# ScalarE squares the projected context keys from their on-chip copy, and rounds the values first

## The chip, the cores and the metric

The kernel runs on one core of one Trainium2 chip. The metric is the device time of one execution in microseconds (us), first instruction to last with a small constant around it. The time before is the median of 3 runs.

## What is computed

One transformer layer on x (8 batch rows, 256 tokens, width 256), with a second input ctx of 1601 positions per row. The attention part, cut to what matters here:

```python
def _ln(x, w, b):
    mu = jnp.mean(x, axis=-1, keepdims=True)
    var = jnp.mean(jnp.square(x - mu), axis=-1, keepdims=True)
    return (x - mu) * jax.lax.rsqrt(var + EPS) * w + b

q = _ln(_fp8_linear_pertensor(ln_out, wq, ...).reshape(b, s, g, hpg, d), qln_w, qln_b)
k, v = ...                                # self keys (normed) and values, 8 groups of width 128
core = _gqa(q, k, v)                      # softmax(q k / sqrt(128)) v, 2 heads per group
qx = _ln(...)                             # a second set of queries
kvx = jnp.einsum('bsi,oi->bso', cond, w_kv_x)      # cond = ctx, 1601 positions
kx, vx = jnp.split(kvx, 2, axis=-1)
kx = _ln(kx.reshape(b, sc, g, d), kxln_w, kxln_b)  # every context key needs its own variance
xout = _gqa(qx, kx, vx)
x = x + tanh(g_xattn) * (quantised concat(core, xout) @ wproj)
```

Behind it stands a top-1 mixture of 8 experts with a shared expert. The change touches only the making of kx and vx.

## The kernel before, in words

The attention part is one software pipeline of 64 bodies: 8 batch rows times 8 groups. A body attends for its own group while it projects the keys and values of a group two ahead and turns and norms those of the next. It has 15 steps, one for each key tile: 2 tiles of self keys and 13 tiles of context keys of 128 positions (the last has 65). In each step TensorE makes the scores two tiles ahead (`scores`, L640 to L642), then the jobs of that step (table `STEP_JOBS`, L62), then multiplies probabilities with values (`pv`, L661 to L663). Numbers are carried as a high half in float16 plus a low half, so products take three matmuls. ScalarE makes the exponentials (`exp`, L769 and L770: once as float32 p_f, once as float16 p_hi). The low half p_lo is made by VectorE for even tiles (L999) and by POOL (GpSimd) for odd ones (L1159).

The jobs share two work slots in PSUM, taken in turn. A job begins on TensorE when the job before the last has released its slot. The job KVj (j from 0 to 6) projects two context tiles (KV6: the last one alone) into a slot: 12 matmuls (L571) give keys and values side by side. Then on ScalarE, in the order of the queue: raw_k, the copy of the keys (L714); for each tile one Square with its sum accumulated into k_square (L716, two instructions: the square and the read of the accumulator); v_hi, the values rounded to float16 (L717), which counts up kv_evac. VectorE waits for kv_evac, subtracts to get v_lo (L899), and that releases the slot. The other jobs that the prediction names: SP projects the self part (L558, v_hi L708), ST turns it (L578, then selfT_hi L721 and L724, selfT_lo L906 and L908; these release the slot), MX multiplies for the maxima (L591, reduced by VectorE in L921, which releases), MS the same for self keys (L596), NS and NC turn the maxima (L602, then selfT_lo L731 on ScalarE), OT and PJ handle the outputs (L608, L758, L613).

In a body the order is: ST0, ST1 (step 0), KV6 (1), MS0, KT0 (2), MX0 (3), KV0 (4), MX4, SP0 (5), MS1, KT1 (6), KV1, SP1 (7), MX1, KV2 (8), OT, MX3 (9), NS (10), KV3 (11), KV4, MX6, MX5 (12), MX2, MX7 (13), KV5, NC (14). `body_jobs` leaves out those without work and adds PJ0 and PJ1 in steps 10 and 11 of one body per row.

The sums of squares are used by VectorE in `norms`: `key_variance` (L943) turns k_square into a variance, `rsqrt` (L162 to L166) follows with one semaphore wait per instruction. The early half (tiles of KV0 to KV2) runs behind KV2 in step 8, in pieces (`SELF_CHAIN`), mixed with `bend` (L970); the late half (KV3 to KV6) runs in one piece in step 3. POOL then multiplies raw_k in place (`scale_keys`, L1137). ScalarE's L744 norms the self part (`SCALE_STEPS`, steps 12 to 14). At a body's start VectorE divides the outputs (L1008, L1009, L1012), and limits and masks them (L819, L820, L822); POOL adds and subtracts (L1105, L1109). In two bodies per row (`MAG_BODIES`) the same is done for the next row's tokens. The queue of SP carries the DMAs; each engine's order is fixed by the code.

## Time and profile before

| | |
|---|---|
| runs | 3438.91, 3430.42, 3437.55 us; median 3437.55 |
| profiled execution | 3439.83 us, its span 3438.1 us |
| TensorE (PE) busy | 2841.1 us, 83% of the span |
| VectorE (DVE) busy | 2771.0 us, 81% |
| ScalarE (ACT) busy | 2335.0 us, 68% |
| GpSimd (POOL) busy | 1301.4 us, 38% |
| L714 raw_k | x448, 165.0 us; ScalarE idle before it 582.4 us, for L571 |
| L899 v_lo | x448, 179.7 us; VectorE idle before it 224.4 us, most of it for L717 |

A busy share is the time in which an engine had an instruction running. Matmuls are pipelined, so TensorE at 83% has little idle time left inside the bodies. "Idle before, releaser" is the time in which an engine had nothing to run and the instruction elsewhere that ended it. Start times and durations of neighbouring instructions on one engine can overlap, because the next one is begun before the last has written all its results.

### The profile page before, as it was taken

Reading aid. Unit: us, or ns where it says so; the run is one execution under the profiler, and the core shown is the slowest. Engines: PE = TensorE matmul, PEld = TensorE weight load, DVE = VectorE, ACT = ScalarE, POOL = GpSimd, SP = SyncE. Lnnn points to the kernel's source line nnn. Section 1 sums busy time; section 2 is a strip of 40 time slices with the busy share of each in tenths; the row PEclk is TensorE's granted clock in tenths of the full one; section 3 lists DMA queues with packets and bytes.
Section 4 is the critical chain, followed back from the end, with each engine's and each line's share of the span. In section 5 each row is a group of like instructions: output and inputs, shape, how many; then the busy total and the mean of one; then the engine's idle time right before and its main releaser. Section 6 shows DMA issues by size and latency. Waiting matters only on the chain. (4 is left out here: it accounts for less than half of the span.)

```text
span 3438.1 us, 82240 instructions
## 1 busy us (share of the span) xinstructions
PE 2841.1 (83%) x27075; PEld 2080.8 (61%) x27075; DVE 2771.0 (81%) x7489; ACT 2335.0 (68%) x6380; POOL 1301.4 (38%) x1438
## 2 busy tenths in 40 slices
PE   0688888888888888888888888888888888888687
PEld 0466666666666666666666666666666666666354
DVE  6689987888878887888878887888878888886533
ACT  3577776777767776777767776777767777776132
POOL 3134433344433533344433433344433433444211
PEclk9899999999999999999999999999999999999898
DMA  5000001000010001000010001000010000000612
GB/s 210 32 13 15 18 28 37 13 15 28 21 34 10 18 28 37 18 10 28 21 34 15 13 28 37 18 10 28 21 34 18 15 23 24 18 18 20 194 64 80
DMA packets 83405, 115.51 MB, mean 34 GB/s; under 512 B 7329, under 2 KB 67617, under 8 KB 82209
## 3 DMA queue, kind: packets, MB, share of 16 engines
q1 hardware_dynamic: 81440, 105.86, 9.8%
q8 instruction: 238, 3.90, 0.5%
q0 software_dynamic: 1536, 4.20, 0.4%
q14 instruction: 191, 1.56, 0.1%
HBM read 83.54 MB, written 26.49 MB: 32 GB/s over the span
## 5 line engine op out<-in xcount | busy, mean ns | idle before, releaser
L1159 POOL TENSOR_TENSOR p_lo<-p_f,p_hi 128x512 f16<-128x512 f32 x448 | 555.8, 1241 | 1570.9 <-ACT p_hi L770 1569.5
L661 PE MATMUL o_ps<-v_hi,p_hi 128*128 128x129 f16 (+1 forms) x3840 | 711.1, 223 | 75.7 <-DVE p_lo L999 52.3
L663 PE MATMUL o_ps<-v_hi,p_lo 128*128 128x129 f16 (+1 forms) x3840 | 710.5, 222 | 0.0
L662 PE MATMUL o_ps<-v_lo,p_hi 128*128 128x128 f16 (+1 forms) x3840 | 708.6, 221 | 0.0
L769 ACT ACTIVATE p_f<-score 128x512 f32<-128x512 f32 (+1 forms) x960 | 577.2, 601 | 18.6 <-PE score L642 11.1
L770 ACT ACTIVATE p_hi<-score 128x512 f16<-128x512 f32 (+1 forms) x960 | 583.4, 608 | 0.0
L714 ACT ACTIVATE raw_k<-work 128x256 f32<-128x256 f32 (+1 forms) x448 | 165.0, 368 | 582.4 <-PE work L571 582.4
L571 PE MATMUL work<-wkv_hi,ctx_hi 128*128 128x256 f16 (+1 forms) x1664 | 461.7, 277 | 96.7 <-DVE selfT_lo L908 69.8
L921 DVE TENSOR_REDUCE mx<-work 128x1 f32<-128x834 f32 x512 | 509.0, 1014 | 5.2 <-PE work L591 5.1
L999 DVE TENSOR_TENSOR p_lo<-p_f,p_hi 128x512 f16<-128x512 f32 (+1 forms) x512 | 456.7, 892 | 48.3 <-ACT p_hi L770 33.4
L661 PEld LDWEIGHTS o_ps<-v_hi,p_hi 128*128 128x128 f16 (+1 forms) x3840 | 378.9, 99 | 135.5 <-DVE p_lo L999 63.6
L571 PE MATMUL work<-wkv_lo,ctx_hi 128*128 128x256 f16 (+1 forms) x1664 | 459.0, 276 | 0.0
L571 PE MATMUL work<-wkv_hi,ctx_lo 128*128 128x256 f16 (+1 forms) x1664 | 459.0, 276 | 0.0
L662 PEld LDWEIGHTS o_ps<-v_lo,p_hi 128*128 128x128 f16 (+1 forms) x3840 | 379.0, 99 | 26.0 <-issue 0.9
L663 PEld LDWEIGHTS o_ps<-v_hi,p_lo 128*128 128x128 f16 (+1 forms) x3840 | 378.9, 99 | 0.0
L640 PE MATMUL score<-selfT_hi,kxT_hi 128*128 128x512 f16 (+1 forms) x832 | 321.3, 386 | 59.9 <-ACT selfT_lo L731 39.0
L899 DVE TENSOR_TENSOR v_lo<-work,v_hi 128x256 f16<-128x256 f32 (+1 forms) x448 | 179.7, 401 | 224.4 <-ACT v_hi L717 214.6
L591 PE MATMUL work<-kxT_hi,selfT_hi 128*128 128x417 f16 x1024 | 261.8, 348 | 107.4 <-DVE v_lo L899 105.6
L641 PE MATMUL score<-selfT_lo,kxT_hi 128*128 128x512 f16 (+1 forms) x832 | 320.4, 385 | 0.0
L642 PE MATMUL score<-selfT_hi,kxT_lo 128*128 128x512 f16 (+1 forms) x832 | 319.9, 385 | 0.0
L571 PEld LDWEIGHTS work<-wkv_hi,ctx_hi 128*128 128x128 f16 (+1 forms) x1664 | 166.7, 100 | 210.2 <-DVE selfT_lo L908 98.2
L1137 POOL TENSOR_TENSOR raw_k<-raw_k,rstd 128x762 f32<-128x762 f32 (+1 forms) x128 | 200.9, 1569 | 148.8 <-DVE rstd L166 148.8
(260 smaller groups left out, 6616.5 us busy)
## 6 DMA issues: line engine op xcount, KB each, us to landing
smooth<-inv_smooth SPq DMA_DIRECT2D x64, 256.0 KB, 3.5
piece<-in_w_experts SPq DMA_DIRECT2D x64, 216.0 KB, 3.1
w_split<-piece_hi SPq DMA_DIRECT2D x64, 108.0 KB, 2.8
w_split<-piece_lo SPq DMA_DIRECT2D x64, 108.0 KB, 3.1
ctx_in<-in_ctxT SPq DMA_DIRECT2D x8, 833.0 KB, 5.1
w_stage<-in_w_self SPq DMA_DIRECT2D x8, 768.0 KB, 7.2
ctx_in<-in_ctxT SPq DMA_DIRECT2D x8, 768.0 KB, 4.4
ew_hi<-w_split SPq DMA_DIRECT2D x1, 6048.0 KB, 25.1
```

Of the source, the lines that this page charges most:

```text
L571: last = nc.tensor.matmul(o, (ctx_hi, ctx_hi, ctx_lo)[part][:, c, t * P:t * P + r], (wkv_hi, wkv_lo, wkv_hi)[part][:, c, bass.ds(wg * 2 * ...
L640: nc.tensor.matmul(o, k_hi, q_hi, start=True, stop=False)
L641: nc.tensor.matmul(o, k_hi, q_lo, start=False, stop=False)
L642: nc.tensor.matmul(o, k_lo, q_hi, start=False, stop=True).then_inc(scores_done, 1)
L661: nc.tensor.matmul(o, ph, v_hi[0:r, ap, k, :], start=first and j in (0, 3), stop=False, skip_group_check=True)
L662: nc.tensor.matmul(o[:, 0:D], ph, v_lo[0:r, ap, k, :], start=False, stop=False, skip_group_check=True)
L663: last = nc.tensor.matmul(o, pl, v_hi[0:r, ap, k, :], start=False, stop=final, skip_group_check=True)
L769: nc.scalar.activation(p_f[0:r, k % RING, :], s, ACT.Exp, scale=SCALE)
L770: nc.scalar.activation(p_hi[0:r, k % RING, :], s, ACT.Exp, scale=SCALE).then_inc(exp_done, 1)
L921: nc.vector.tensor_reduce(mx[:, j % 2, 4 + j // 2:5 + j // 2], spans, AX_XY, ALU.max).then_inc(free, 1)
L999: nc.vector.tensor_tensor(p_lo[0:r, k % RING, :], p_f[0:r, k % RING, :], p_hi[0:r, k % RING, :], ALU.subtract)\
L1159: nc.gpsimd.tensor_tensor(p_lo[0:r, m % RING, :], p_f[0:r, m % RING, :], p_hi[0:r, m % RING, :], ALU.subtract).then_inc(plo_pool, 1)
```

## The change

On ScalarE the values' rounding (v_hi) comes directly behind the copy of the keys. The squares come last and read the copy raw_k in SBUF, where before they read the slot in PSUM. The copy counts up a new semaphore, raw_k_copied, for which ScalarE waits ahead of the squares; the last square of a job counts up another, k_squared, for which VectorE waits ahead of `key_variance`. kv_evac is still counted up by v_hi.

```diff
--- before.py
+++ after.py
@@ -484,6 +484,8 @@
         ro_mag = sem("ro_mag")
         ro_sum = sem("ro_sum")
         ro_done = sem("ro_done")
+        raw_k_copied = sem("raw_k_copied")
+        k_squared = sem("k_squared")
         rq_mag = sem("rq_mag")
         rq_sum = sem("rq_sum")
         rq_done = sem("rq_done")
@@ -711,10 +713,13 @@
                     t0, n = KV_TILES[j]
                     r = rows_of(t0)
                     o = w[0:r, 0:n * 2 * D].rearrange("p (t n) -> p t n", n=2 * D)
-                    nc.scalar.activation(raw_k[0:r, t0:t0 + n, :], o[:, :, 0:D], ACT.Copy)
+                    row = self.kv_home(j)[0]
+                    nc.scalar.activation(raw_k[0:r, t0:t0 + n, :], o[:, :, 0:D], ACT.Copy).then_inc(raw_k_copied, 1)
+                    nc.scalar.activation(v_hi[0:r, vp, ST + t0:ST + t0 + n, 0:D], o[:, :, D:2 * D], ACT.Copy).then_inc(kv_evac, 1)
+                    act.wait_ge(raw_k_copied, row * len(KV_TILES) + (j + 1))
                     for t in range(t0, t0 + n):
-                        nc.scalar.activation(square[0:r, t, :], o[:, t - t0, 0:D], ACT.Square, accum_out=k_square[0:r, t:t + 1])
-                    nc.scalar.activation(v_hi[0:r, vp, ST + t0:ST + t0 + n, 0:D], o[:, :, D:2 * D], ACT.Copy).then_inc(kv_evac, 1)
+                        last = nc.scalar.activation(square[0:r, t, :], raw_k[0:r, t, :], ACT.Square, accum_out=k_square[0:r, t:t + 1])
+                    last.then_inc(k_squared, 1)
                 elif kind == "ST":
                     tokens = slice(j * P, (j + 1) * P)
                     for o, n, by in ((0, 2, 0), (3, 2, 1)):
@@ -956,6 +961,7 @@
                     dve.wait_ge(stat_step, base + 1)
                     yield from moments(nc, stats[:], D, mean[:, 0:10], None, [x[:, 0:10] for x in (st_a, st_b, st_c, st_d)],
                                        eps_w[:, 0:10], wait)
+                dve.wait_ge(k_squared, row * len(KV_TILES) + (3, len(KV_TILES))[half])
                 yield wait(self.key_variance(half))
                 for _ in rsqrt(nc, rstd[:, lo:hi], st_d[:, lo:hi], st_c[:, lo:hi], wait):
                     if after_mean:
```

## Rows read from the trace of the kernel before

**Rows 1.** who waited for whom, whole span: us in total, times, longest us

```profile
DVE v_lo L899 <- ACT v_hi L717: 214.6, 222, 4.2
...
PE work L591 <- DVE v_lo L899: 105.6, 92, 1.9
...
PE work L571 <- DVE selfT_lo L908: 69.8, 58, 1.3
...
PE o_ps L661 <- DVE p_lo L999: 52.3, 56, 2.2
...
PE score L640 <- ACT selfT_lo L731: 39.0, 57, 1.4
...
PE work L558 <- DVE v_lo L899: 33.4, 56, 1.1
...
PE work L613 <- DVE mx L921: 11.0, 7, 1.6
```

**Rows 2.** timeline, KV2 to pv: start us, us, engine, line, ... [idle before <-releaser]

```profile
1286.79 0.38 ACT L714 ACTIVATE raw_k<-work 128x256 f32<-128x256 f32 x1 [0.99 <-PE work L571]
...
1287.07 0.27 ACT L716 ACTIVATE square<-work 128x128 bf16<-128x128 f32 x1
...
1287.57 0.39 ACT L717 ACTIVATE v_hi<-work 128x256 f16<-128x256 f32 x1
...
1287.83 0.62 ACT L769 ACTIVATE p_f<-score 128x512 f32<-128x512 f32 x1
...
1287.99 0.42 DVE L899 TENSOR_TENSOR v_lo<-work,v_hi 128x256 f16<-128x256 f32 x1 [0.89 <-ACT v_hi L717]
...
1289.40 0.17 DVE L943 TENSOR_SCALAR st_d<-k_square 128x6 f32<-128x6 f32 x1
...
1290.55 0.68 DVE L999 TENSOR_TENSOR p_lo<-p_f,p_hi 128x512 f16<-128x512 f32 x1
...
1291.29 0.23 PE L661 MATMUL o_ps<-v_hi,p_hi 128*128 128x129 f16 x1 [0.65 <-DVE p_lo L999]
```

**Rows 3.** groups by line and shape, whole span: xcount | busy us, mean ns | idle

```profile
L744 ACT ACTIVATE raw_self<-bent,norm_bias,rstd 128x127 f32<-128x127 f32 x512 | 210.5, 494 | 17.9 <-DVE norm_bias L985 17.4
...
L708 ACT ACTIVATE v_hi<-work,cols 128x128 f16<-128x128 f32 x128 | 46.6, 364 | 0.0
```

**Rows 4.** timeline, behind KV0 of another body

```profile
1513.91 0.40 ACT L717 ACTIVATE v_hi<-work 128x256 f16<-128x256 f32 x1
...
1514.87 0.42 DVE L899 TENSOR_TENSOR v_lo<-work,v_hi 128x256 f16<-128x256 f32 x1
```

**Rows 5.** timeline, behind KV2 of a body that rounds tokens

```profile
1526.60 2.13 POOL L1109 TENSOR_TENSOR rq<-q_sum,q_mag 128x1024 bf16<-128x1024 f32 x1
...
1527.95 0.81 DVE L178 TENSOR_TENSOR st_a<-stats 128x10 f32<-128x10 f32 x1
```

**Rows 6.** timeline, behind KV4 of the plain body

```profile
1298.47 0.53 PE L591 MATMUL work<-kxT_hi,selfT_hi 128*128 128x417 f16 x2 [1.37 <-DVE v_lo L899]
...
1300.46 0.69 DVE L999 TENSOR_TENSOR p_lo<-p_f,p_hi 65x512 f16<-65x512 f32 x1 [0.18 <-ACT p_hi L770]
```

**Rows 7.** timeline, from KV5 into the next body

```profile
1304.56 0.22 PE L663 MATMUL o_ps<-v_hi,p_lo 65*128 65x129 f16 x1
...
1305.26 0.17 DVE L1008 RECIPROCAL o_rinv<-o_ps 128x3 f32<-128x3 f32 x1
...
1306.74 1.38 POOL L1159 TENSOR_TENSOR p_lo<-p_f,p_hi 128x512 f16<-128x512 f32 x1 [6.56 <-ACT p_hi L770]
...
1307.14 1.26 DVE L820 TENSOR_SCALAR q_mag<-yo 128x1024 uint16<-128x1024 uint16 x1
...
1308.44 0.43 DVE L822 TENSOR_SCALAR q_mag<-q_mag 128x1024 bf16<-128x1024 bf16 x1
```

**Rows 8.** line L820: duration ns min/median/max, first and last start us

```profile
L820 DVE TENSOR_SCALAR q_mag<-yo x64: 426/1266/1269, 207.9 to 3184.6; 128x1024 uint16<-128x1024 uint16 x64
L820 DVE TENSOR_SCALAR q_mag<-rq x16: 427/428/429, 79.4 to 2726.8; 128x1024 uint16<-128x1024 uint16 x16
```

## The prediction, as it went on record before the changed kernel was run

> **What bounds the kernel now.** First the busy shares of the page: TensorE 83% of the span, the fullest engine, VectorE 81%, ScalarE 68%. A change pays only if it shortens a stretch in which TensorE is idle, or moves everything behind one. So the second view is the list of waits. [rows 1] It has two kinds of line that bear on this change. VectorE stands idle 214.6 us in 222 of the 448 projections until ScalarE has rounded the values (v_hi), and TensorE stands idle 105.6 + 33.4 us until VectorE's v_lo, which comes right behind, has released the work slot. Read by itself this looks like up to 139 us of TensorE time. The other lines (selfT_lo L908, p_lo L999, selfT_lo L731) have nothing to do with the projections' slots; whether they move hangs on what VectorE and ScalarE did before. So the third view is the timeline of one plain body, 1285.9 to 1310 us, read engine by engine; a few stretches of another body stand beside it. 0.3% is 10.3 us, about what a measurement of this kernel can tell from no change.
>
> **The direct effect.** A two-tile projection has on ScalarE raw_k at 1286.79, the first square at 1287.07 (0.28 later), v_hi at 1287.57, the exp behind it at 1287.83, and on VectorE v_lo at 1287.99. [rows 2] The two squares with their two accumulator reads fill 1287.07 to 1287.57, 0.50 us. After the change v_hi starts 0.28 behind raw_k, so it and whatever waits for it are 0.50 us earlier; in the one-tile projection (KV6) 0.25. The squares follow v_hi, so the next ScalarE instruction begins when it did before, plus what the squares got dearer.
>
> **What the squares cost from SBUF.** No square reads SBUF in the trace. Nearest rows: a square from PSUM takes 0.27 us [rows 2]; v_hi of the self part, as wide and from PSUM too but with one per-partition scale, 0.36, so such an operand costs some 0.09; L744 reads 127 columns from SBUF with two of them and takes 0.49. [rows 3] 0.27 + 2 x 0.09 = 0.45 leaves 0.04 us for the source. Bounds: 0 (the accumulator read behind it may hide it) and 0.22 (all of L744's excess). I take 0.04, because it is what the rows leave once the operands are out. For 832 squares that is 33 us of ScalarE, which is 68% busy, and only what stands on a chain counts.
> The Trainium skill ("VectorE: DVE Perf Modes", the TRN2 errata on SBUF-source operations) speaks against the change here: it says such ScalarE operations pay a fixed extra per instruction, 224 against 172 cycles, an estimate of 0.043 us at 1.2 GHz. By that rule the sum below would be 1 us worse (5 squares on the chain of each body).
>
> **The waits added.** ScalarE waits for its own raw_k. That copy takes 0.38 us, and the first square can't be issued before 0.28 + 0.26 = 0.54 us (v_hi to exp is 1287.57 to 1287.83), so the copy is over 0.16 us before the square's turn: nothing. If it did stall, the exp behind it would be late. VectorE waits for the squares ahead of L943; the whole rsqrt chain, p_lo L999 and the maxima are queued behind that. With v_hi at 1287.07 the squares end near 1288.0; L943 would come at 1288.90 (1289.40 less 0.50). That is 0.9 us of cover; for the late half (behind KV6) the squares are older. One more semaphore to test, 0 to 0.05 us per body; I take 0. No DMA moves, none is passed; the queues of SP and POOL are unchanged.
>
> **Where 0.50 us reaches TensorE.** In the order of a body:
> - KV0: v_hi starts at 1513.91 and v_lo only at 1514.87, with no idle time noted: VectorE is in its late rsqrt chain until then. [rows 4] The 33.4 us of L558 stay. 0.
> - KV1: no named wait of TensorE follows. 0.
> - KV2: VectorE is idle 0.89 before v_lo. Then it runs without a hole through the moments, L943 and bent to p_lo L999 at 1290.55, for which TensorE waits 0.65 us (L661). [rows 2] All of it comes 0.50 earlier, and 0.50 of the 0.65 goes. What comes next (KV3's slot, freed by the same VectorE chain) moves too. The wait is there 56 times. In the two bodies of a row that round tokens (MAG_BODIES, 14 times) it is worth nothing: L178 takes 0.81 us there and ends with a POOL operation that ends at 1528.73. [rows 5] 42 are left, and in 7 bodies more PJ0 (L613) waits for the same chain: 49 x 0.50 = 24.5 us.
> - KV4: here stands the largest wait, 1.37 us, and it does shrink by 0.50. But then p_lo L999 (1300.46) waits for ScalarE's exp, 0.18 idle, and that exp stands behind the squares and L744; the maximum behind p_lo frees the slot of KV5. [rows 6] That path starts at the end of KV4's matmuls and gets no shorter. TensorE would reach KV5 0.5 early and wait there: 0, with the two squares' 0.08 added.
> - KV5: TensorE waits for selfT_lo L731, which stands behind the squares as before: plus 0.08. v_lo is 0.50 earlier, though. VectorE's next, L1008 at 1305.26, then waits for pv's end (1304.56 + 0.22) and moves by some 0.42. [rows 7]
> - KV6: one square before an exp, whose p_lo feeds a POOL chain that VectorE waits for: plus 0.04.
>
> **The lock.** At the start of a body VectorE's L820 is issued at 1307.14 while POOL's p_lo L1159 runs from 1306.74 to 1308.12; L820 takes 1.26 and ends 0.28 behind it. [rows 7] Its median is 1266 ns, while the same line on other data needs 428. [rows 8] With L1008 0.42 earlier L820 is issued at 1306.72. POOL's p_lo waits for an exp behind L731, so it comes 0.08 later: 1306.82. VectorE is first by 0.10 us. Then L820 takes 0.43, POOL is held up a little (to 1308.2), and now L822 is locked until POOL is done: it ends near 1308.45 instead of 1308.87. L908 is 0.41 earlier, and TensorE's 1.2 us wait for it before KV6 (58 times) is that much shorter: 58 x 0.41 = 23.8 us.
> The Trainium skill ("SBUF — State Buffer", who interferes with whom) states that the port pair shared by the two goes for a whole instruction to whoever issues first. The trace agrees (L820's 1.26 us); by that rule the 0.10 us decides the 24 us.
>
> **The sum.** 24.5 + 23.8, less the squares on the chain, (1 + 2 + 2) x 0.04 = 0.20 per body, 12.8 us for 64: 35.5 us faster. The first two bodies, which only project, give 0 to 3 us; not counted. The profiled execution took 3439.83 (span 3438.1 and 1.7 around it) and would take 3404; it stood 2.3 above the median of the runs, 3437.55, from which I forecast 3402 us. With 0 for the source it would be 3389; with 0.22 per square (70 us) 3459, which I think unlikely, since L744's operands would have to be free.
>
> **Rivals.**
> 1. POOL gets the port first. For it: the margin is 0.10 us. Against: every term of that margin is read from rows. The start of a body then gives nothing: 24.5 - 12.8 = 12 us, 3426 us.
> 2. The gain is hidden anyway. For it: half of the v_lo already start without waiting for v_hi, and at KV4 and KV0 I find it hidden myself. Against: TensorE's 0.65 us has a named releaser. If the chain from KV2 meets another lock or an exp, what is left is about what the squares cost: 3437 us.
> 3. Slower. The mechanism is ScalarE as the releaser: the dearer squares stand before L731, before the last exp and before KV6's, 0.20 us per body, 12.8 us, 3450. It decides from the point where the two gains on VectorE together bring under 0.20 us per body. For it: the 39.0 us that TensorE waits for L731. Against: the 0.89 us before v_lo are real idle time.
> 4. More than forecast: KV4's 0.50 us are kept in some 40 bodies (in the others VectorE is late there itself; my estimate from the longer of the waits), 20 us: 3382. Against it is p_lo's wait for exp.
> That the change doesn't do what it says I exclude: the order in the code is the order on the queue.
>
> **How the numbers follow.** Forecast 0.52, lock lost 0.18, hidden 0.12, slower 0.10, more 0.08. The time is the likeliest's, 3402. The range 3382 to 3444 leaves out the slower case and about half of the last one. Faster by over 0.3% (under 3427): the forecast, the last, and just over half of the lock case, 0.70. Within: the rest of that and most of the hidden case, 0.19. Slower 0.11.
>
> **What would show it.** Right: v_lo's 214.6 us of waiting falls to some 110; L820's median falls to about 430 and L822 takes over 1 us; L661's wait for p_lo falls from 52 to under 35 and L571's for L908 from 69.8 to about 46; L591's wait for v_lo falls, while L571 gets a longer one for the maximum L921; L640's for L731 grows by 5; squares take some 0.31. Wrong: L820 still at 1.26 (rival 1), TensorE's wait for p_lo unchanged (rival 2), a square far over 0.32 (rival 3), or no longer wait for L921 at KV5 (rival 4).

## The result, and the profile after

The changed kernel took 3398.04 us (median of 3 runs, 3397.11 to 3405.08), a ratio of 0.9897 to the kernel before, with a 95% interval of 0.9867 to 0.9926. A second, longer comparison (experiment 12) gave 0.9909, 0.9893 to 0.9926. The forecast was 3402 us. The profiled execution took 3397.11 us, its span 3395.3.

Line numbers move by 2 to 6: raw_k is now L717, v_hi L718, the squares L721, L736 is the old L731, v_lo L904, selfT_lo L913, mx L926, p_lo L1005 (VectorE) and L1165 (POOL), the rounding operations L825 and L827; on TensorE L573 is the old L571, L560 the old L558, L593 L591, L642 L640, L663 L661. First the list of waits (us in total, times, longest us), against [rows 1]:

```profile
DVE v_lo L904 <- ACT v_hi L718: 103.2, 177, 3.7
PE work L593 <- DVE v_lo L904: 95.2, 88, 2.4
PE score L642 <- ACT selfT_lo L736: 43.5, 57, 1.5
PE work L573 <- DVE selfT_lo L913: 41.0, 59, 0.8
PE o_ps L663 <- DVE p_lo L1005: 40.9, 56, 2.4
PE work L560 <- DVE v_lo L904: 35.9, 56, 0.9
PE work L573 <- DVE mx L926: 21.1, 38, 2.8
```

VectorE waits half as long for v_hi as before (214.6); for the self part's v_hi (L710) it waits 73.3 us instead of 50.9. TensorE got less of that: 28.8 us at L573 for selfT_lo, 11.4 for p_lo, 10.4 at L593 for v_lo, and 4.5 more waiting for L736. The largest fall is at an instruction that no projection releases directly.

The plain body again, from KV2 to pv, as in [rows 2]:

```profile
1271.50 0.38 ACT L717 ACTIVATE raw_k<-work 128x256 f32<-128x256 f32 x1 [0.99 <-PE work L573]
1271.78 0.38 ACT L718 ACTIVATE v_hi<-work 128x256 f16<-128x256 f32 x1
1272.04 0.31 ACT L721 ACTIVATE square<-raw_k 128x128 bf16<-128x128 f32 x1
1272.19 0.43 DVE L904 TENSOR_TENSOR v_lo<-work,v_hi 128x256 f16<-128x256 f32 x1 [0.37 <-ACT v_hi L718]
...
1273.59 0.17 DVE L948 TENSOR_SCALAR st_d<-k_square 128x6 f32<-128x6 f32 x1
...
1274.75 0.68 DVE L1005 TENSOR_TENSOR p_lo<-p_f,p_hi 128x512 f16<-128x512 f32 x1
...
1275.49 0.23 PE L663 MATMUL o_ps<-v_hi,p_hi 128*128 128x129 f16 x1 [0.26 <-DVE p_lo L1005]
```

v_hi stands 0.28 us behind raw_k (0.78 before), VectorE is idle 0.37 instead of 0.89, and from raw_k to TensorE's L663 it is 3.99 us instead of 4.50: the 0.51 came through whole. The last square starts at 1272.34 and L948 at 1273.59, so the added wait of VectorE is covered. The idle time named at L663 fell by only 0.39 (0.65 to 0.26); the other 0.11 us are there before it, as L593 starts 1.58 us behind raw_k and L591 started 1.69 behind it.

And the end of the body, as in [rows 7]:

```profile
1287.98 0.38 ACT L717 ACTIVATE raw_k<-work 128x256 f32<-128x256 f32 x1 [0.36 <-PE work L573]
...
1289.10 0.18 DVE L1014 RECIPROCAL o_rinv<-o_ps 128x3 f32<-128x3 f32 x1
...
1290.99 0.43 DVE L825 TENSOR_SCALAR q_mag<-yo 128x1024 uint16<-128x1024 uint16 x1
1291.10 1.33 POOL L1165 TENSOR_TENSOR p_lo<-p_f,p_hi 128x512 f16<-128x512 f32 x1 [6.47 <-ACT p_hi L775]
1291.45 1.27 DVE L827 TENSOR_SCALAR q_mag<-q_mag 128x1024 bf16<-128x1024 bf16 x1
...
1293.75 0.30 PE L573 MATMUL work<-wkv_hi,ctx_hi 128*65 128x256 f16 x1 [0.69 <-DVE selfT_lo L913]
```

VectorE now begins L825 0.11 us ahead of POOL's p_lo (0.40 behind it before). L825 takes 0.43 instead of 1.26 us, and it is the second operation, L827, that lasts until POOL is done. Over the whole span (duration ns min/median/max):

```profile
L825 DVE TENSOR_SCALAR q_mag<-yo x64: 426/427/1269, 204.1 to 3139.9; 128x1024 uint16<-128x1024 uint16 x64
L721 ACT ACTIVATE square<-raw_k x832: 300/309/313, 102.8 to 3085.0; 128x128 bf16<-128x128 f32 x154, 65x128 bf16<-65x128 f32 x13
```

The median of L825 was 1266. A square takes 309 ns from SBUF; from PSUM it took 272 at the median.

### The profile page after: what moved, and what is told of

It reads as the page before. It is cut to its first block and busy times, and to the rows that moved or that the text cites. A ratio compares the mean times of both kernels' runs of the same rounds, so it can differ in the third digit from the quotient of the medians.

```text
span 3395.3 us, 82696 instructions
## 1 busy us (share of the span) xinstructions
PE 2835.8 (84%) x27075; PEld 2075.1 (61%) x27075; DVE 2799.1 (82%) x7489; ACT 2361.2 (70%) x6380; POOL 1298.4 (38%) x1438
## 5 line engine op out<-in xcount | busy, mean ns | idle before, releaser
L1165 POOL TENSOR_TENSOR p_lo<-p_f,p_hi 128x512 f16<-128x512 f32 x448 | 550.7, 1229 | 1553.8 <-ACT p_hi L775 1547.0
L663 PE MATMUL o_ps<-v_hi,p_hi 128*128 128x129 f16 (+1 forms) x3840 | 711.7, 223 | 63.9 <-DVE p_lo L1005 40.9
L774 ACT ACTIVATE p_f<-score 128x512 f32<-128x512 f32 (+1 forms) x960 | 570.4, 594 | 16.9 <-PE score L644 8.3
L775 ACT ACTIVATE p_hi<-score 128x512 f16<-128x512 f32 (+1 forms) x960 | 576.6, 601 | 0.0
L717 ACT ACTIVATE raw_k<-work 128x256 f32<-128x256 f32 (+1 forms) x448 | 165.0, 368 | 517.7 <-PE work L573 517.6
L573 PE MATMUL work<-wkv_hi,ctx_hi 128*128 128x256 f16 (+1 forms) x1664 | 461.1, 277 | 74.6 <-DVE selfT_lo L913 41.0
L926 DVE TENSOR_REDUCE mx<-work 128x1 f32<-128x834 f32 x512 | 509.0, 1013 | 4.0 <-PE work L593 3.7
L1005 DVE TENSOR_TENSOR p_lo<-p_f,p_hi 128x512 f16<-128x512 f32 (+1 forms) x512 | 452.7, 884 | 63.9 <-ACT p_hi L775 45.1
L573 PE MATMUL work<-wkv_lo,ctx_hi 128*128 128x256 f16 (+1 forms) x1664 | 458.4, 275 | 0.0
L573 PE MATMUL work<-wkv_hi,ctx_lo 128*128 128x256 f16 (+1 forms) x1664 | 458.2, 275 | 0.0
L663 PEld LDWEIGHTS o_ps<-v_hi,p_hi 128*128 128x128 f16 (+1 forms) x3840 | 379.4, 99 | 124.2 <-DVE p_lo L1005 52.3
L642 PE MATMUL score<-selfT_hi,kxT_hi 128*128 128x512 f16 (+1 forms) x832 | 318.0, 382 | 63.4 <-ACT selfT_lo L736 43.5
L593 PE MATMUL work<-kxT_hi,selfT_hi 128*128 128x417 f16 x1024 | 261.7, 348 | 97.1 <-DVE v_lo L904 95.2
L643 PE MATMUL score<-selfT_lo,kxT_hi 128*128 128x512 f16 (+1 forms) x832 | 317.0, 381 | 0.0
L573 PEld LDWEIGHTS work<-wkv_hi,ctx_hi 128*128 128x128 f16 (+1 forms) x1664 | 165.9, 100 | 195.3 <-DVE selfT_lo L913 70.0
L904 DVE TENSOR_TENSOR v_lo<-work,v_hi 128x256 f16<-128x256 f32 (+1 forms) x448 | 179.2, 400 | 111.8 <-ACT v_hi L718 103.2
```

The costliest lines, as they stand in the source:

```text
L573: last = nc.tensor.matmul(o, (ctx_hi, ctx_hi, ctx_lo)[part][:, c, t * P:t * P + r], (wkv_hi, wkv_lo, wkv_hi)[part][:, c, bass.ds(wg * 2 * ...
L642: nc.tensor.matmul(o, k_hi, q_hi, start=True, stop=False)
L643: nc.tensor.matmul(o, k_hi, q_lo, start=False, stop=False)
L663: nc.tensor.matmul(o, ph, v_hi[0:r, ap, k, :], start=first and j in (0, 3), stop=False, skip_group_check=True)
L774: nc.scalar.activation(p_f[0:r, k % RING, :], s, ACT.Exp, scale=SCALE)
L775: nc.scalar.activation(p_hi[0:r, k % RING, :], s, ACT.Exp, scale=SCALE).then_inc(exp_done, 1)
```

## Which part brings it: experiments 1 to 3

The order within a projection was chosen for each tile: for the tiles named, the changed order; for the others, the old one with the squares from PSUM. The kernels of experiments 1 to 4 were compared with the kernel before on one chip (3433.01 us there). Gains are told by the ratio.

```diff
+                    if j not in new:     # the old order, squares from the slot
+                        for t in range(t0, t0 + n):
+                            last = nc.scalar.activation(square[...], o[:, t - t0, 0:D], ACT.Square, accum_out=...)
+                    nc.scalar.activation(v_hi[...], ...).then_inc(kv_evac, 1)
+                    if j in new:         # the changed order, squares from raw_k
```

**Experiment 1, only KV5 changed** (new = 5).

> The changed order in KV5 alone; in the other six the squares stand ahead of v_hi and read PSUM as before. Theory A (two chains carry the gain, the start of a body and KV2 to p_lo): the start of a body keeps its gain, 58 x 0.41 = 24 us, less KV5's two dearer squares, 64 x 0.08 = 5: 3419 us, and L820's line takes some 0.5 us as in the changed kernel. Theory B (every earlier release of a slot brings its share: VectorE's idle time before v_lo is what is given back): KV5 has about a quarter of that idle time, so about 10 us: 3428.

Measured 3417.63 us, ratio 0.995 (0.9934 to 0.9967), 17 us. L573's wait for selfT_lo is 40.6 us in 58 cases, all of what the full change brings there; the wait for p_lo stays at 53.2. The first rounding operation has a mean of 506 ns (1161 before).

**Experiment 2, only KV2 changed.**

> The changed order in KV2 alone. Theory A: 49 x 0.50 = 24.5 us and no dearer square on a chain: 3413 us, TensorE's wait for p_lo at this place down by 0.4 to 0.5 in 42 bodies, L820's line still at 1.2 us. Theory B: about a quarter of the 40 us: 3428.

Measured 3417.57 us, ratio 0.9954 (0.9937 to 0.997), 16 us, not 24. L663's wait for p_lo falls to 40.9 as in the full change, and the rounding operation stays at 1069 ns. But the wait of TensorE at L593 rises:

```profile
PE work L593 <- DVE v_lo L909: 109.4, 92, 2.5
PE o_ps L663 <- DVE p_lo L1010: 40.9, 56, 2.4
```

A row has eight bodies, each of its own kind (the plain body shown above is a first one), and the trace gives the length of each, from KV6's raw_k to the next one's (us, rows 2 to 7; "or" and "once" where a kind comes in two lengths; "changed" is read from its two profiles):

| body of the row | before | only KV5 (1) | only KV2 (2) | changed | port lost (9) |
|---|---|---|---|---|---|
| 1st | 44.26 | 43.81 | 43.74 | 43.42 | 43.80 |
| 2nd | 56.0 | 54.7 | 54.0 | 53.2 to 54.6 | 54.3 |
| 3rd | 48.16 | 48.15 | 48.63 | 48.16 | 48.55 |
| 4th | 45.80 | 45.50 | 45.66 | 45.27 | 45.66 |
| 5th | 45.46 | 45.26 | 45.19 | 44.87 | 45.17 |
| 6th | 47.50 | 47.04 | 45.87, once 47.52 | 45.51 or 47.18 | 45.89 or 47.3 |
| 7th | 47.55 | 47.09, once 46.07 | 47.58 | 46.17 or 47.19 | 47.57 |
| 8th | 50.99 | 50.58, once 52.83 | 51.21 | 50.61 or 53.0 | 50.93 |

KV2's predicted step, 0.52 us, is whole in the first body alone. The fourth and fifth get 0.14 and 0.27, the third, seventh and eighth nothing or less than nothing. Read from raw_k to raw_k, the stretch from KV2 to KV3 is 0.52 us shorter in the first, second, third and fifth body and 0.38 in the fourth. The third gives it back from KV4 to KV5 (0.74 more) and from KV0 to KV1 (0.25 more), the fourth in part from KV4 to KV5 (0.23), the fifth from KV0 to KV1 (0.24). In the third, read in the full change's trace, the wait for p_lo falls by 0.40 us and L593's for KV4's v_lo grows from 1.88 to 2.34. The second and sixth give the rest of the 16 us, by steps of over 1.5 us that no part of the forecast has; TensorE's clock is in both (last section).

**Experiment 3, all but KV2 and KV5.**

> The changed order in KV0, KV1, KV3, KV4 and KV6, the order of before in KV2 and KV5. Theory A: nothing is gained, although KV4 stands ahead of TensorE's largest wait for v_lo; the squares of KV4 and KV6 cost 0.12 us per body: 3445 us, with L591's wait for v_lo smaller and the wait for the maximum before KV5 larger. Theory B: over half of the gain, 3415 or less.

Measured 3441.98 us, ratio 1.0024 (1.0014 to 1.0034), 8 us slower. The direct reading, that v_lo frees the slot and TensorE waits for the slot, is true here and worthless:

```profile
PE work L593 <- DVE v_lo L909: 87.0, 91, 1.9
PE work L573 <- DVE selfT_lo L918: 71.5, 59, 1.4
PE work L573 <- DVE mx L931: 22.3, 55, 2.8
```

L593's wait falls by 18.6 us (105.6 before), the largest fall of any kernel here, and the kernel is slower. TensorE comes to KV5 earlier and waits there for the maximum, 55 times (14 times, 15.0 us, before). These 7 us are not all of the 18.6; the plain body says it plainer: from KV4's raw_k to KV5's it is 6.96 us, against 6.93 before. The third, fifth and eighth bodies are 0.45, 0.30 and 0.24 us longer. Which of the squares or of the waits make them so the run does not say.

## What the squares cost: experiment 5

```diff
-    last = nc.scalar.activation(square[...], raw_k[0:r, t, :], ACT.Square, accum_out=...)
+    last = nc.scalar.activation(square[...], raw_k[0:r, t, :], ACT.Square, scale=cols[0:r, 31:32], accum_out=...)
```

> The changed kernel, with a scale read from a column of ones given to each square of the projected keys; nothing else differs. A scale from a column makes an activation of such a width dearer: L749 (128x127 with scale and bias from columns) starts its next 0.48 us earlier than the end of it shows, against 0.31 us for a square, so I estimate 0.05 to 0.15 us a square. Theory (the squares now lie only before ScalarE's next exponentials, and the chain from these runs through KV5's L736 and through KV4 and KV6): some 5 of a body's 13 squares count, 64 bodies, so with 0.09 us a square the time rises by 0.45 us a body, 29 us, to about 3427 us, and the wait of TensorE's L642 for L736 grows by 57 x 0.18 = 10 us from 43.5. v_lo's wait for v_hi stays at 103, since the squares stand behind v_hi. Rival (the squares are on no chain any more, ScalarE has slack behind them): within 5 us of the changed kernel's 3398 to 3402 us, and L642's wait stays within 3 us of 43.5.

Measured 3416.24 us, ratio 0.9954 (0.9937 to 0.997), some 16 us above the changed kernel (0.9909) where 29 were expected. A square takes 398 ns at the median, 89 more, and the first body 43.70 us, 0.28 more than the changed kernel's 43.42. That is three squares, not five. L643 (L642 in the changed kernel) seems to show two of them:

```profile
PE score L643 <- ACT selfT_lo L737: 54.2, 57, 1.8
```

10.7 us more in 57 cases is 0.19, two squares of KV5. But they cost nothing: TensorE's next wait, at L574 for selfT_lo, falls from 41.0 to 31.0 us, and from KV5's raw_k to KV6's matmul it is 5.78 us, 5.77 in the changed kernel. What selfT_lo hangs on there is the port (next section), and KV5's squares stand in its shadow. The three that count are KV6's one, 0.09 us from KV0's raw_k to KV1's (9.01 instead of 8.92; experiment 10 moves it away and gains 0.26 there), and KV4's two, 0.18 us from KV4's raw_k to KV5's. KV4's raw_k and the norm of the self part behind the squares, in the changed kernel and in this one, and this one's KV5:

```profile
1280.98 0.38 ACT L717 ACTIVATE raw_k<-work 128x256 f32<-128x256 f32 x1 [0.43 <-PE work L573]
1282.14 1.64 ACT L749 ACTIVATE raw_self<-bent,norm_bias,rstd 128x127 f32<-128x127 f32 x4
...
1288.91 0.38 ACT L718 ACTIVATE raw_k<-work 128x256 f32<-128x256 f32 x1 [0.24 <-PE work L574]
1290.26 1.64 ACT L750 ACTIVATE raw_self<-bent,norm_bias,rstd 128x127 f32<-128x127 f32 x4
...
1296.10 0.38 ACT L718 ACTIVATE raw_k<-work 128x256 f32<-128x256 f32 x1 [0.35 <-PE work L574]
```

The norm starts 1.35 us behind raw_k instead of 1.16, and KV5's raw_k 7.19 instead of 7.00. In this body VectorE's norm_bias, which the norm reads, is late by as much, and the two can't be told apart; in the second, sixth and eighth bodies, where the norm does not wait for it, the same stretch grows by the same 0.19 (6.96 to 7.15).

## The shared port: experiments 4, 8, 9 and 7

The port is what the prediction calls the lock: VectorE and POOL share it. Something was put on VectorE between the clamp (L824) and the first rounding operation, to have POOL come first again.

```diff
 wait(nc.vector.tensor_scalar(y, y, FP8_MAX, -FP8_MAX, ALU.min, ALU.max))
+for i in range(3): nc.vector.memset(mx[:, 1, i:i + 1], 0.0)          # experiment 4
+nc.vector.memset(idle[:], 0.0)                                       # experiment 8, 128x256 f32
+nc.vector.scalar_tensor_tensor(out=idle[:], in0=smooth[:, self.ap, 0:D], scalar=o_rinv[:, 1, 0:1], in1=smooth[...])  # 9
 wait(nc.vector.tensor_scalar(q_mag[:].bitcast(U16), y.bitcast(U16), ...))
```

**Experiment 4, three fills of one column.**

> The changed kernel with three memsets of one column on VectorE between the first and the second rounding operation of the outputs (its line 825), together over 0.15 us: more than the 0.11 us by which VectorE is ahead of POOL's p_lo there. Theory A (the lock decides): line 825 takes 1.26 us again, its successor 0.43, and the start of a body loses all it had gained: 3398 + 58 x 0.41 = 3422 us. Rival (no lock, only an earlier start): the loss is the delay itself, 58 x 0.2 = 12 us: 3410, with line 825 still near 0.5.

It did not do what it was for: the fills delayed the rounding operation by 0.03 us (0.49 behind the clamp's start instead of 0.46), less than the margin of 0.11, and it kept its mean of 499 ns. 3407.04 us, ratio 0.9912 (0.9891 to 0.9933), the changed kernel's. It says only that the margin holds 0.03.

**Experiment 8, a fill of 256 columns.**

> The changed kernel with one more operation on VectorE, a fill of an unused 128x256 tile between the clamp L824 and the first rounding operation L825 of the attention output; it delays L825 by more than the 0.11 us by which it was ahead of POOL's p_lo (columns of one element, three of them, gave only 0.03 us, and changed nothing). Theory: POOL's p_lo now comes first, the first rounding operation takes 1.0 to 1.3 us again and the second about 0.43, both end 0.4 us later than in the changed kernel, TensorE's wait at L573 for L913 rises from 41 to 60 to 70 us, and the time rises by some 20 to 26 us to 3418 to 3426 us. Rival (the gain of KV5 came from v_lo's earlier start alone; the second rounding operation ends with POOL's in either case): the first operation may lengthen but the time stays within 6 us of 3400 us.

Measured 3411.61 us, ratio 0.9939 (0.9922 to 0.9955): between the two expectations, and for a third reason. The timeline:

```profile
1297.88 0.43 DVE L825 TENSOR_SCALAR yo<-yo 128x1024 bf16<-128x1024 bf16 x1
1298.43 0.27 DVE L827 MEMSET idle<- 128x256 f32 x1
1298.45 1.54 POOL L1168 TENSOR_TENSOR p_lo<-p_f,p_hi 128x512 f16<-128x512 f32 x1 [6.47 <-ACT p_hi L776]
1298.62 0.36 DVE L828 TENSOR_SCALAR q_mag<-yo 128x1024 uint16<-128x1024 uint16 x1
1299.01 1.26 DVE L830 TENSOR_SCALAR q_mag<-q_mag 128x1024 bf16<-128x1024 bf16 x1
```

POOL began first, 0.17 us ahead of the rounding operation, and still came second: it took 1.54 us where it takes 1.16 undisturbed, so it stood still for 0.38, while the rounding operation took no more than ever. All behind came 0.20 us later. Either the fill, begun 0.02 us before POOL, held the port until the next operation took it over, or POOL asks for the port later than its shown start; this run can't tell.

**Experiment 9, an operation with two sources.**

> The changed kernel with one operation of two sources (smooth times smooth with the factor of o_rinv, 128x128, its result used by nobody) on VectorE between the clamp L824 and the first rounding operation. The fill of the run before it had kept POOL's p_lo off: POOL's operation took 1.54 us instead of 1.16 to 1.33 us, the first rounding operation stayed short (402 ns), and all was shifted by the 0.27 us of the fill. An operation with two sources (L904: POOL and VectorE beside it go at their own pace) should leave POOL its way in. It lasts 0.15 to 0.3 us. Theory (of the two, the one that comes first has the shared port, and the price of coming second is that two operations of VectorE instead of one end behind POOL's): the first rounding operation returns to over 1000 ns and the second to about 430, their end comes 0.4 us later, TensorE's wait at L573 for L913 rises from 41 to 60 to 70 us, and the time rises by 18 to 26 us against the changed kernel: ratio 0.995 to 0.998 of the kernel before. Rival (only the start of VectorE's chain counts, the port evens out): the time rises by the operation's own length at most, 58 x 0.2 = 12 us, ratio below 0.994.

Measured 3414.1 us, ratio 0.9936 (0.992 to 0.9953).

```profile
1297.77 0.35 DVE L827 SCALAR_TENSOR_TENSOR idle<-smooth,o_rinv 128x128 bf16<-128x128 f32 x1
1297.88 1.27 POOL L1169 TENSOR_TENSOR p_lo<-p_f,p_hi 128x512 f16<-128x512 f32 x1 [6.48 <-ACT p_hi L776]
1298.04 1.39 DVE L829 TENSOR_SCALAR q_mag<-yo 128x1024 uint16<-128x1024 uint16 x1
1299.47 0.43 DVE L831 TENSOR_SCALAR q_mag<-q_mag 128x1024 bf16<-128x1024 bf16 x1
```

This one lets POOL in. The two durations change places in 56 of the 64 bodies (means 1263 and 427 ns), and L574's wait for selfT_lo is 62.5 us, 21.5 more than in the changed kernel and near the 69.8 of [rows 1]. In the table above its column stands 0.30 to 0.40 us above the changed kernel's in every kind, length for length, save the second, which varies by itself, and the long form of the sixth (0.1); 0.38 in most. Over some 56 bodies that is 20 us. The whole time rose less, by 0.27% or 9 us against the 0.9909 (13 against the 0.9897): the long form of the eighth body, 2.4 us more (the seventh ahead of it is then 1.0 shorter), stands two times in the six rows of the changed kernel's first profile, four times in its second, and never here; the long form of the sixth stands four times in each of those, and two times here.

**Experiment 7, KV5's squares moved behind the next body's exponentials of tile 2.**

> Only the squares of KV5 are moved further back, behind the next body's exponentials of tile 2; all else is the changed kernel. It tells how far the order of VectorE's L825 and POOL's p_lo decides: L736 and the two exponentials behind it come 0.6 us earlier, so POOL's p_lo starts about 0.5 us ahead of L825 instead of 0.11 us behind. Theory (who starts first has the port): the mean of L825 returns from 506 to over 1000 ns and that of L827 falls from 1014 to about 430; TensorE's wait at L573 for L913 rises from 41 us by 58 x 0.41 less what the earlier start gives back. L642's wait for L736 falls from 43.5 to 5 to 15 us, 57 x 0.5 = 29 us gained, 0 to 24 us lost again: 3370 to 3400 us. Rival (the length of the two rounding operations has another cause, such as their own operands): L825 stays at 506 and the time falls to 3370 us or less.

Measured 3408.04 us, ratio 0.993 (0.9914 to 0.9947). L642's wait for its selfT_lo fell from 43.5 to 9.5 us, 34 us, and none of it was kept:

```profile
1293.50 1.16 POOL L1176 TENSOR_TENSOR p_lo<-p_f,p_hi 128x512 f16<-128x512 f32 x1 [5.88 <-ACT p_hi L780]
1293.52 1.43 DVE L835 TENSOR_SCALAR yo<-yo 128x1024 bf16<-128x1024 bf16 x1
1294.97 0.43 DVE L836 TENSOR_SCALAR q_mag<-yo 128x1024 uint16<-128x1024 uint16 x1
...
1296.90 0.30 PE L573 MATMUL work<-wkv_hi,ctx_hi 128*65 128x256 f16 x1 [1.43 <-DVE selfT_lo L924]
```

I expected POOL to be ahead of the rounding operation. It was even ahead of the clamp, by 0.02 us; so the clamp took 1.43 us and three operations of VectorE instead of one ended behind POOL's. The waits of L573 for selfT_lo rose to 82.3 us, and the plain body lasts 43.57 us, 0.15 more than in the changed kernel. The lead of 0.02 us was enough for POOL here, so a late request of POOL's alone does not explain experiment 8.

One interval puts these in a row: from the start of KV5's raw_k to TensorE's first matmul of KV6, in the same body. Save the second body of a row, it stands within 0.05 us of the value given in nearly all bodies of rows 2 to 8 (in experiment 2 the eighth has 6.43). The first two lines are the kernel before:

```profile
1303.71 0.38 ACT L714 ACTIVATE raw_k<-work 128x256 f32<-128x256 f32 x1 [0.40 <-PE work L571]
...
1309.90 0.30 PE L571 MATMUL work<-wkv_hi,ctx_hi 128*65 128x256 f16 x1 [1.20 <-DVE selfT_lo L908]
```

| kernel | KV5's raw_k to KV6's matmul | who has the port first |
|---|---|---|
| before | 6.19 us | POOL |
| 2, only KV2 | 6.19 | POOL |
| 1, only KV5 | 5.76 | VectorE |
| changed | 5.77 | VectorE |
| 8, a fill | 5.97 | VectorE, 0.20 later |
| 9, two sources | 6.16 | POOL, ahead of the rounding |
| 7, KV5's squares later | 5.93 | POOL, ahead of the clamp, 0.6 earlier |

With v_lo as early as in the changed kernel but the port lost, experiment 9 is back at the old interval but for 0.03 us. So v_lo's earlier start has next to no worth of its own at KV5: it wins a race.

## Squares further back: experiments 6, 10 and 11

```diff
-                    (the squares of KV4, KV5, KV6 directly behind v_hi)
+                    if prep and k == 1: self.squares(5, self.pr)     # 6 and 7: behind exp of tile 2, next body
+                    if prep and k == 2: self.squares(6, self.pr)     # 6 and 10: behind exp of tile 3, next body
+                    if proj and k == 13: self.squares(4, self.pq)    # 6, 10 and 11: behind exp of tile 14
```

**Experiment 6, all three.**

> The squares of three of the seven key tiles are moved further back in ScalarE's order: those of KV4 behind the exponentials of tile 14, those of KV5 behind the next body's exponentials of tile 2, those of KV6 behind its exponentials of tile 3. Theory (ScalarE's order ahead of L736 and of the exponentials is what TensorE's next scores wait for): L736, which has two squares of 0.31 us ahead of it, comes 0.6 us earlier, and L642's wait of 43.5 us for it falls below 15; the exponentials after KV4 come 0.6 us earlier, and TensorE's waits at L593 and at L663 after it fall: 0.5 to 1.3 us a body, so 3315 to 3370 us. What would eat it: POOL's p_lo behind those exponentials then starts 0.6 us earlier too, ahead of VectorE's L825 by 0.5 us instead of 0.11 us behind, and the long rounding operation is then the first again (a mean of over 1000 ns instead of 506), which costs 58 x 0.41 = 24 us. Rival (ScalarE's order there is hidden by VectorE's and TensorE's own work): within 6 us of 3400 us.

Measured 3386.04 us, ratio 0.9864 (0.9848 to 0.9881): a gain, far under the expected one, with the port lost as feared (872 ns in the mean, L573's wait for selfT_lo 78.2 us). POOL's p_lo and the clamp begin within 0.01 us of each other in most bodies here, and it goes either way: in 28 of 64 the clamp is the long one, and in 22 of these the interval of the table above is 5.91 to 5.94 us; where the rounding operation is the long one it is 5.72 to 5.76, no more than with the port won, since POOL is done 0.6 us earlier. So losing the port cost at most 0.18 us a body here, not 0.41.

**Experiment 10, without KV5's.**

> The squares of KV4 are moved behind the exponentials of tile 14 and those of KV6 behind the next body's of tile 3; KV5's stand where the changed kernel has them. Moving KV5's alone made the kernel slower than the changed one (0.993 against 0.9897 of before), moving all three made it faster (0.9864). Theory (the moves add up, and KV5's is the harmful one since it brings POOL's p_lo ahead of VectorE's clamp): the sum of the two comparisons gives 0.9864 - (0.993 - 0.9897) = 0.983 of the kernel before, some 3375 us, with the first rounding operation at about 506 ns and L573's wait for L913 at 41 us or less. Rival (the three only gain together, since TensorE's lead from KV4's move is taken by the same VectorE chain): 0.988 to 0.990, and L573's waits for L913 and L926 rise by what L593's and L642's fall.

Measured 3379.77 us beside 3436.7, ratio 0.9837 (0.982 to 0.9853): the best kernel of the study, 0.7% under the changed one. The first rounding operation is at 506 ns. The intervals of experiments 6 and 10 overlap, and the first body lasts 43.24 us here and 43.23 there: that KV5's squares do harm further back is shown by experiment 7, and little of it between these two.

**Experiment 11, only KV4's.**

> Of those moves only KV4's: its squares stand behind the exponentials of tile 14. In the changed kernel TensorE waits 1.21 us at L593 for KV4's v_lo, which VectorE does behind L926 without idle time, and ScalarE's 0.6 us of squares stand between v_hi and the exponentials behind them. Theory (the p_lo of the tile behind KV4 and then L593 or L663 wait for those exponentials): 0.3 us a body, 64 bodies, 19 us faster than the changed kernel: ratio 0.984. Rival (KV4's place is bound by VectorE, as the experiment with only KV0, KV1, KV3, KV4 and KV6 changed showed, and the whole gain of the three moves is KV6's): within 5 us of the changed kernel, ratio 0.988 to 0.991.

Measured 3386.52 us beside 3436.7, ratio 0.9856 (0.984 to 0.9873). Faster as the theory said, but not where it said. The plain body lasts 43.50 us, no less than the changed kernel's 43.42; its 1.21 us wait at L593 is the same. Where KV4's squares stood, ScalarE now waits for VectorE's norm_bias, and the norm starts 1.16 us behind raw_k as in the changed kernel:

```profile
1276.42 0.38 ACT L716 ACTIVATE raw_k<-work 128x256 f32<-128x256 f32 x1 [0.43 <-PE work L573]
1277.58 1.64 ACT L754 ACTIVATE raw_self<-bent,norm_bias,rstd 128x127 f32<-128x127 f32 x4 [0.51 <-DVE norm_bias L1002]
```

What went is in the second body of a row (it has the output projection), in the sixth (it rounds the next row's tokens) and in the eighth, where KV5 waited 0.36, 0.23 to 0.37 and 0.18 us at L573 for the maximum; that wait is gone:

```profile
L573 PE MATMUL work<-wkv_hi,ctx_hi 128*128 128x256 f16 (+1 forms) x1664 | 461.3, 277 | 66.6 <-DVE selfT_lo L924 41.6 <-DVE mx L937 12.6 <-DVE xq_lo L898 5.8
```

(Line, operation, count, busy us and mean ns, idle us before it and whom it waited for: 12.6 us for mx, 21.1 in the changed kernel, of which 6 us are in these three bodies. From KV4's raw_k to KV5's they are 0.47, 0.47 and 0.15 us shorter, 8 us over the rows and near half of the gain; the other half has no single name, and a part of it is TensorE's clock: the long form of the eighth body (53.0 us) stands once in six rows here, and four times in experiment 12.) KV6's square, moved as well in experiment 10, gives 0.26 us in the first body (43.24, from 43.50), which over 64 bodies would be 17 us; 7 were measured between the two kernels, whose intervals overlap, and the long form of the eighth body stands in all six rows there.

**Experiment 12, the changed kernel in more rounds.**

> The changed kernel itself, in more rounds. Its first comparison, 0.9897 with an interval from 0.9867 to 0.9926, is too wide to say whether its parts add up: KV5's part alone gave 0.995, KV2's alone 0.9954, the other five tiles' 1.0024, together 0.9928. Theory (the parts add up, and the first comparison lay at its edge): 0.992 to 0.994, 3410 us beside 3435. Rival (the parts help each other, as where the earlier start of KV2's side is kept only since KV5's side no longer takes it back): 0.988 to 0.991, 3398 us beside 3435. The kernel with KV4's squares further back, 0.9856, and that with KV4's and KV6's, 0.9837, stand against the ratio found here.

Measured 3407.21 us beside 3439.02, ratio 0.9909 (0.9893 to 0.9926). It lies between theory and rival: the parts together (0.9928, itself uncertain by some 0.003) and the whole are not told apart. In the first body of a row they nearly add up: -0.45 (KV5), -0.52 (KV2) and +0.04 (the rest) are -0.93, against -0.84 in the changed kernel. In the sixth to eighth they can't be added, since the two lengths come and go.

## Why the prediction was right, and where it was not

**The direct effect: right.** v_hi came 0.50 us earlier, and v_lo's waiting fell from 214.6 to 103.2 us (110 forecast).

**The squares: right in size, too many on the chain.** 0.04 us each was forecast, 0.037 measured (309 against 272 ns). The Trainium skill ("VectorE: DVE Perf Modes", the TRN2 errata) gives 224 against 172 cycles, an estimate of 0.043 us at 1.2 GHz; the trace agrees within 0.006. The wrong term is "(1 + 2 + 2)": experiment 5 shows three squares on the chain, so 3 x 0.037 x 64 = 7 us where 12.8 was written. The two too many are KV5's ("plus 0.08"): L736 does come later by them and TensorE waits longer for it, but its next wait, for selfT_lo, is set by the port and takes that up. KV4's two cost what was written, 0.07 us from KV4's raw_k to KV5's (6.93 to 7.00), and KV6's one 0.03 (8.89 to 8.92 from KV0 to KV1).

**The added waits: right,** nothing seen at L948 or at the squares.

**KV0, KV1, KV4: right.** Experiment 3 is the test: L593's wait falls, L573's for the maximum takes a part of its place, from KV4's raw_k to KV5's it is 6.96 us (6.93 before), and nothing is gained. Rival 4 falls with it.

**KV2: the mechanism right, the size not.** 0.51 us arrived in a plain body, but 16 us in the whole instead of 24.5. The step that failed is "what comes next moves too", counted for 49 bodies: it is kept in the first body of a row and in the last row's (13 in all, 7 us), in the third the lead is lost again at KV4, where VectorE sets the time, and in the fourth and fifth about half of it or more is gone (experiment 2). In these kinds of body rival 2 was right in part. The sign that I gave, L661's wait for p_lo under 35 us, was missed too (40.9): the wait fell by 0.4 us in the first, third and fifth body of a row and by 0.24 in the fourth, the second has none, and in the sixth and seventh it rose by 0.1 to 0.2.

**KV5 and the lock: right, with the margin.** 0.10 us forecast, 0.11 measured, and experiment 9 shows that without it the interval is the old one. L573's wait lost 28.8 us (24 forecast), and the port is worth 0.38 us in nearly every body (0.41 forecast); the whole time keeps less of it, 17 us in experiment 1, squares included, and 9 to 13 between experiment 9 and the changed kernel. Rival 1 was the close one: it was 0.11 us away. The Trainium skill ("SBUF — State Buffer", who interferes with whom) has the shared port go for a whole instruction to whoever issues first. The trace agrees in experiments 7 and 9; in experiment 8, by the shown starts, it does not: POOL began 0.17 us before the rounding operation and had to let it pass.

**The sum.** 3402 us was forecast and 3398 measured; the two ratios, 0.9897 and 0.9909 of 3437.55, are 3402 and 3406. In a plain body the terms add up: -0.52 (KV2 to KV3), -0.43 (KV5 to KV6), +0.07 (KV4 to KV5) and +0.03 (KV0 to KV1) are -0.85, and it went from 44.26 to 43.42. In the whole the agreement is partly luck. KV2's term was too large in most bodies and the squares' too dear by 6 us, and what the second, sixth, seventh and eighth bodies gained or lost by other steps and by the clock stands in no term. In rows 2 to 7 the bodies of the changed kernel are 30.0 us shorter than before in the first profile and 27.2 in the second; 18.4 and 15.5 of that stand in these four kinds, most of it in the second body (11 us). The clock's part there is 8 to 10 us by an estimate from the lengths: the rows in which the granted clock is another than before, times what a body of that kind gets shorter with it. That is 1.4 or 2.2 us for the second body (56.0, 54.6 and 53.7 us at 0.94, 0.97 and 1.00 in experiment 3's kernel), 1.7 for the sixth, 1.0 for the seventh, and 2.4 for the eighth, which went the other way. Without it the changed kernel would have stood at some 3408 to 3414 us, above the forecast and inside the range. What sets the clock off in one row and not in the next the profiles do not show.

## What to carry to other kernels

Where two engines share a port, price an edit by whose operation comes first after it. The same 0.5 us on ScalarE was worth 0.43 us in nearly every body when VectorE began first (experiment 1, 17 us) and 0.03 when GpSimd did (experiment 9); a margin of 0.11 us is fragile, and moving a step "out of the way" (experiment 7) can lose the race for you. A large named wait (L593 for v_lo) is no measure of the gain: ask for each place what is late next, and test places one by one. A wait that grows (L643 in experiment 5) is no measure of a cost either, when a later wait shrinks by as much. When a step is to be deferred, look for the places where something waits right behind it (KV6, and KV4 in three bodies of a row), and leave it where it holds a competitor back (KV5).

## What the runs showed of the hardware

What stands on VectorE ahead of a contested operation decides as much as the order of starts (experiments 8 and 9): with a fill there POOL, begun 0.17 us before the rounding operation, lost the port and its 1.16 us became 1.54; with a two-source operation there it began 0.16 us before, won it and took 1.27.

An activation's own extra can be read by itself: a square of 128 columns takes 272 ns from PSUM, 309 from SBUF, and 398 from SBUF with a scale from a column.

Bodies of one kind in one kernel come in several lengths with TensorE's clock. Two eighth bodies of the changed kernel, then a second body of the kernel before and two of the changed one (window, length, then busy us of TensorE, weight loads, VectorE, ScalarE, POOL, and the granted clock):

```profile
818.36:868.98 50.62, 41.35 (x414) 30.35 (x415) 42.99 (x116) 39.28 (x106) 17.85 (x21) 1.00 0.05 15
1198.13:1251.21 53.08, 44.23 (x414) 32.55 (x415) 43.07 (x116) 39.30 (x106) 17.85 (x21) 0.94 0.04 15
...
925.07:981.04 55.97, 49.15 (x462) 37.68 (x460) 38.91 (x108) 34.44 (x97) 18.17 (x21) 0.94 0.15 45
...
912.40:966.51 54.11, 47.98 (x462) 37.16 (x460) 40.03 (x108) 34.83 (x97) 18.30 (x21) 0.97 0.14 47
2437.17:2490.35 53.18, 46.52 (x462) 35.63 (x460) 39.24 (x108) 34.73 (x97) 17.94 (x21) 1.00 0.14 44
```

The second line is 2.46 us longer than the first at a granted clock of 0.94, and TensorE's busy time grew by 2.88 while the other engines' stayed: a part of it ran at 1.2 GHz instead of 2.4. The sixth bodies of that profile show the same: 45.51 us at 1.00, 47.17 at 0.96. In rows 2 to 7 of the kernel before all six stood at 47.50 (at 45.83 and 1.00 in its first row), and in the changed one some are at 45.5; its eighth bodies stood at 51.0, and some are now at 53.0. So with an edit of half a microsecond bodies move from one length to the other, both ways, by two to five times its own size, and within one execution they do so from row to row. The first body has one length in all rows but the first, 43.41 to 43.44 us; the parts of this change are read better there than in the whole time, where effects of 5 to 10 us stayed unresolved.
